# Two transformer layers on eight cores: the middle stage reordered, and every activation tile turned by TensorE

**Profiler page.** How to read it: one execution, slowest core, us unless ns; L and a number is a source line. 1 busy time by engine, 2 the same in 40 slices (tenths; PEclk the granted TensorE clock), 3 DMA queues, 4 the chain that set the end, 5 groups by cost and what they waited for, 6 DMA issues and landing times.

```text
span 3058.3 us, 58130 instructions; the slowest of 8 cores (3048.8 to 3058.3 us)
## 1 busy us (share of the span) xinstructions
PE 2804.0 (92%) x20426; PEld 1291.3 (42%) x20806; DVE 1375.5 (45%) x2336; ACT 1667.0 (55%) x1756; POOL 691.4 (23%) x1164
## 2 busy tenths in 40 slices
PE   6889998799999978878999989989989999999998
PEld 3434443344444433333444444444444444444433
DVE  2545577466566532242253262262252352442543
ACT  3343434244443457866647848758758658668210
POOL 2344546133333301020030040030030120220311
PEclk9999999899999999998999999999999999999999
DMA  8664868778756542738654544444554454353442
GB/s 159 163 175 135 188 142 175 155 174 174 173 142 149 130 136 77 182 104 192 173 150 152 163 142 158 153 150 140 146 164 156 125 180 146 120 184 123 115 141 90
DMA packets 357804, 458.40 MB, mean 150 GB/s; under 512 B 210832, under 2 KB 241552, under 8 KB 356368
## 3 DMA queue, kind: packets, MB, share of 16 engines
q1 hardware_dynamic: 340656, 414.81, 46.7%
q0 software_dynamic: 16864, 39.85, 9.0%
HBM read 361.25 MB, written 105.91 MB: 153 GB/s over the span
## 4 chain that ended last, share of the span: by engine, by line
PE 77%; DVE 7%; issue 5%; DMA 4%; ACT 3%; POOL 3%; SPq 1%; DVEq 0%; POOLq 0%; ACTq 0%
PE ps L1068 11%; PE ps L1354 11%; PE ps L1361 11%; PE ps L1372 9%; PE ps L1061 9%; PE ps L1318 8%; PE p_t L1334 5%; PE p_n L1334 4%; PE ps L1181 3%; PE ps L1106 3%; PE p_n L1061 2%; DVE c_o L1812 1%; ACT c_pt L1517 1%; DMA b_hx<-r_h 1%; DMA a_wkT<-l_wkT 1%
## 5 line engine op out<-in xcount | busy, mean ns | idle before, releaser
L1517 ACT ACTIVATE c_pt<-ps,negm 128x1024 bf16<-128x1024 f32 x1024 | 1081.3, 1113 | 361.0 <-PE ps L1320 360.9
L1354 PE MATMUL ps<-c_h,c_wg 128*128 128x512 bf16 x1383 | 334.6, 382 | 42.7 <-DMA c_h<-c_h 23.3
L1842 DVE SCALAR_TENSOR_TENSOR c_th<-c_th,ps 128x512 f32<-128x512 f32 x192 | 132.1, 688 | 518.6 <-ACT c_th L1530 518.6
L1318 PE MATMUL ps<-c_q,c_k 64*128 64x512 bf16 x1024 | 316.2, 384 | 49.9 <-ACT c_pt L1517 39.5
L1361 PE MATMUL ps<-c_h,c_wu 128*128 128x512 bf16 x1523 | 361.1, 379 | 0.7
L1372 PE MATMUL ps<-c_wd,c_hh 128*128 128x512 bf16 x1475 | 338.7, 380 | 16.3 <-DVE c_o L1806 10.3
L1320 PE MATMUL ps<-c_q,c_k 64*128 64x512 bf16 x1024 | 317.3, 385 | 0.0
L1334 PE MATMUL p_t<-c_v,c_pt 128*128 128x65 bf16 x4096 | 278.7, 196 | 24.3 <-DVE c_ar L1788 24.3
L1334 PEld LDWEIGHTS p_t<-c_v,c_pt 128*128 128x128 bf16 x4096 | 187.0, 98 | 220.1 <-issue 219.9
L1334 PE MATMUL p_n<-c_v,c_pt 128*128 128x65 bf16 x4096 | 272.6, 194 | 0.0
L277 POOL TENSOR_SCALAR c_pof<-c_pof 128x1 f32<-128x1 f32 x32 | 6.1, 192 | 1147.9 <-DVE c_pof L272 1147.9
(11 more groups left out here) (204 smaller groups left out, 3853.7 us busy)
## 6 DMA issues: line engine op xcount, KB each, us to landing
c_wg<-s_wg SPq DMA_DIRECT2D x192, 256.0 KB, 2.9
c_wu<-s_wu SPq DMA_DIRECT2D x192, 256.0 KB, 3.8
c_v<-s_v SPq DMA_DIRECT2D x64, 576.0 KB, 5.6
s_x<-r_xt SPq DMA_DIRECT2D x64, 512.0 KB, 5.1
c_k<-s_k SPq DMA_DIRECT2D x64, 512.0 KB, 4.4
r_xa<-x SPq DMA_DIRECT2D x32, 512.0 KB, 4.8
r_xt<-x SPq DMA_DIRECT2D x32, 512.0 KB, 4.1
r_xa<-s_x SPq DMA_DIRECT2D x32, 512.0 KB, 5.5
```

What stands on the lines that cost most here:

```text
L1318: mm(bank[:, 0:512], k_[0:64, tc * 128:(tc + 1) * 128], q_[0:64, :], start=True, stop=True, tile_position=(0, 0))
L1354: ins = mm(M.ab[0], M.wg[n % NW][:, dc * 128:(dc + 1) * 128], M.h3[:, dc * TG:(dc + 1) * TG], start=(dc == 0), stop=(dc == DC - 1))
L1517: do(M.pt[n % 4][:], M.pair[n % 2], AF.Exp, bias=M.negm[:, at:at + 1]).then_inc(S_.exp, 1)
L1842: e.scalar_tensor_tensor(M.cth[n % 2][:], M.cth[n % 2][:], 1.0, M.ab[0], op0=ALU.add, op1=ALU.mult).then_inc(S_.gate_ev, 1)
```

**Old kernel.**

- time, median of 3 runs (lowest, highest): 3055.63 us (3051.88, 3058.34)
- profiled execution, span of the slowest core: 3058.3 us
- spans of the eight cores: 3048.8 to 3058.3 us
- TensorE (PE) busy: 2804.0 us, 92%
- ScalarE (ACT) busy: 1667.0 us, 55%
- VectorE (DVE) busy: 1375.5 us, 45%
- chain that ended last: PE 77%, DVE 7%, issue 5%, DMA 4%, ACT 3%, POOL 3%
- DMA: 458.40 MB, mean 150 GB/s
- DMA transposes: 32 each of `b_hx`, `b_h`, `c_a`, `c_h`, 24 of `a_h0`; median 3.1 to 6.1 us to landing

**Task.**

```python
# 1: attention of one head; the value is scaled by the row sum of the softmax
A = softmax(tril(Q @ K.T) / sqrt(1024)); out = einsum('bqk,bql->bql', A, V)
# 2: feed-forward part with a shift by one token
xr = mu_r * x + (1 - mu_r) * x_prev;  xk = mu_k * x + (1 - mu_k) * x_prev
out = sigmoid(xr @ W_r.T) * (square(relu(xk @ W_k.T)) @ W_v.T)
# 3: attention of 16 heads of 64, no mask
A = gelu(softmax(Q @ K.T / 8) @ V);  out = x + A @ Wpost
# 4: gated feed-forward part, hidden width 3072, weights are integers / 127
out = (silu(x @ wg.T) * (x @ wu.T)) @ wd.T
```

**Patch.**

1. Order of the middle stage. The second sublayer runs ahead: the projections of group g come in two halves, `q_first` and `q_second`, after the second sublayer's groups 2g+1 and 2g+2. Only the projections of groups 0 to 3 (the first sequence) are in the middle stage; those of groups 4, 5 and 6 (72 chunks) run beside the first attention group, the 24 chunks of group 7 at the start of the second one. The second sublayer is finished before attention begins.
2. The turned tiles of x2 go to DRAM (`h_out`, 256 KB a tile) and come back as a group of 1 MB (`h2_in`) into one of two buffers.
3. No DMA transpose is left. The 24 other tiles of kind a, 32 of b and 32 of c are turned by TensorE into the bank `p_t` and copied out by ScalarE; the 32 tiles of the attention's result (`a_flip`) and the 32 of the last sublayer (`h3_flip`) are turned by TensorE into one of the two banks `ab`, which the chunks use too, and copied out by VectorE.

```diff
         def flip():
+            n = self.turn_n[kind, T]
+            if n:
+                self.until("flip", *self.turn_at[n - 1])
             if before is not None:
                 before()
             self.put("flip", kind, T)
-            if not by_dma(kind, T):
-                self.tick(1.1)
+            if kind == "c":
+                self.h_outs[n % 2] += 16
+                self.h_out[T] = n % 2, self.h_outs[n % 2]
+                self.after(2.0, lambda: self.put("h_out", T))
+            self.tick(0.5)
...
+    def q_first(self, g):
+        self.until("h2_in", g)
+        for ti in range(4):
+            self.v_tile(4 * g + ti)
+        for p in range(2):
+            self.qk(g, True, p)
+
+    def q_second(self, g):
+        for p in range(2, 4):
+            self.qk(g, True, p)
+        for p in range(4):
+            self.qk(g, False, p)
+        self.after(2.5, lambda: self.h2_in(g + 1 if g < 3 else 5))
+
     def middle(self):
         self.put("middle")
-        for G in range(7):
+        halves = [h for g in range(4) for h in ((self.q_first, g), (self.q_second, g))]
+        for G in range(8):
             for ti in range(4):
                 self.f_tile(4 * G + ti)
...
+            if G == 7:
+                break
             self.mix("r", G + 1, 2.3)
             for p in range(4):
                 self.keys(G + 1, p)
...
-            for ti in range(4):
-                self.v_tile(4 * G + ti)
-                if G < 6:
-                    self.after(1.0, lambda G=G, ti=ti: self.prep1(G + 2, ti))
...
+            if G == 0:
+                self.after(20.0, lambda: self.h2_in(0))
+            else:
+                half, g = halves[G - 1]
+                half(g)
+        self.put("wp_load")
+        self.after(20.0, lambda: self.h2_in(4))
+        self.q_first(3)
+        self.q_second(3)
+        self.put("prefetch")
+        for J in range(NK):
+            self.put("kvq", J)
+        self.bound(0)
         self.beside()
...
     def beside(self):
...
-            for p in range(4):
-                self.n_qk(6, is_q, p)
-        for T in range(28, 32):
-            self.n_f_tile(T)
-        for T in range(28, 32):
-            self.n_v_tile(T)
...
+        n, free = 0, 4
+        for G in (4, 5, 6):
+            for _ in self.projections(G):
+                n += 1
...
+                while self.n_att * (72 - free) < 64 * (n - free):
+                    self.go(1)
...
+    def gelu(self, G):
+
+        def flip(n):
+            if n % 4:
+                self.until("a_flip", n - 1)
+            self.turn_ab("a_flip", n)
+            self.put("a_flip", n)
+            self.tick(0.5)
+
+        self.put("gelu", G)
+        for ti in range(4):
+            self.after(2.6 + 2.0 * ti, lambda ti=ti: flip(4 * G + ti))
...
+    def first_ffn(self):
+
+        last = self.projections(7)
+        for _ in range(6):
+            next(last)
+            yield 0.0
+        self.until("a_flip", 3)
+        self.again(0)
+        for T in range(4):
+            if T == 3:
+                self.again(3)
+            for w in self.w_post(T, T < 2):
+                yield w
+                yield next(last)
+        yield from last
+        self.sums()
+        self.bound(1)
+        yield from self.gate_up(0)
...
+        elif step == "a_flip":
+            n, = k
+            b, who = P.ab["a_flip", n]
+            ab_free(pe, S_, who)
+            pe.wait_ge(S_.gelu, n + 1)
+            a = M.ar[:, n % 4 * D:(n % 4 + 1) * D]
+            for c in range(DC):
+                ins = nc.tensor.transpose(M.abt[b][:, c * 128:(c + 1) * 128], a[:, c * 128:(c + 1) * 128], M.ident[:])
+            ins.then_inc(S_.a_turned, 1)
...
             if G and pc == 0:
-                for ti in range(4):
-                    v.wait_ge(S_.a_turned[ti], 16 * G)
+                v.wait_ge(S_.a_turned, 4 * G)
...
-            if by_dma(kind, T):
-                sp.wait_ge(S_.normed, n + 1)
-                nc.sync.dma_start_transpose(out=dst, in_=M.h[n % 2][:]).then_inc(
-                    S_.d_turned[P.d_turn[kind, T][0]], 16)
+        elif step == "h_out":
+            T, = k
+            n = P.turn_n["c", T]
+            sp.wait_ge(S_.flipped, n + 1)
+            go(out=SCR["h"][T], in_=M.h[n % 2][:]).then_inc(S_.h_out[n % 2], 16)
+        elif step == "h2_in":
+            G, = k
+            for ti in range(4):
+                stored(sp, S_, P, 4 * G + ti)
...
+            go(out=h2_of(M, G)[:].rearrange("p (t e) -> p t e", e=D),
+               in_=SCR["h"][4 * G: 4 * G + 4].rearrange("t p e -> p t e")).then_inc(S_.h2_in, 16)
```

More of the change, by code:

```diff
@@ L74, in __init__ @@
         self.x2_in, self.x3_out = some("x2_in", 3), some("x3_out", 3)
-        self.w_in, self.turned3 = some("w_in", NW), some("turned3", 2)
+        self.w_in = some("w_in", NW)
         self.z_in, self.out = some("z_in", 2), some("out", 2)
@@ L86, in __init__ @@
         self.d_agg, self.d_fac = one("d_agg"), one("d_fac")
-        self.normed, self.turned, self.d_turned = one("normed"), one("turned"), some("d_turned", 2)
-        self.flip_act = one("flip_act")
+        self.normed, self.turned, self.h_out = one("normed"), one("turned"), some("h_out", 2)
+        self.h2_in = one("h2_in")
+        self.flipped = one("flipped")
         self.v0, self.v0_bias = one("v0"), one("v0_bias")
@@ L108, in __init__ @@
         self.score, self.exp, self.weigh, self.fin = one("score"), one("exp"), one("weigh"), one("fin")
-        self.a_turned = some("a_turned", 4)
+        self.a_turned, self.a_flipped = one("a_turned"), one("a_flipped")
+        self.h3_turned, self.h3_flipped = one("h3_turned"), one("h3_flipped")
         self.gelu, self.wp, self.wp_ev = one("gelu"), one("wp"), one("wp_ev")
@@ L184, in __init__ @@
         t2 = [sb("b_t4", D, BF16)]
+        top, self.off = self.off, e1 - 8 * KB
+        late = [sb(f"b_t{i}", D, BF16) for i in range(5, 9)]
+        self.off = top
         self.f_n, self.c_n = norm("b_post"), norm("b_pre2")
@@ L194, in __init__ @@
         t2_at = self.off
-        self.t2 = [sb(f"b_t{i}", D, BF16) for i in range(4)] + t2
+        self.t2 = [sb(f"b_t{i}", D, BF16) for i in range(4)] + t2 + late
         self.mu = sb("b_mu", 16, F32)
@@ L257, in psum @@
         self.acc = [p_t[:].bitcast(F32), p_n[:]]
+        self.abt = [ab.bitcast(BF16) for ab in self.ab]
         self.gb = [p_n[:], ps[:, 2048:2560], ps[:, 2560:3072]]
@@ L326, in t2_free @@
         return
-    if who[0] == "kh":
+    if who[0] == "middle":
+        w.wait_ge(sems.x2, 32)
+        for T in (30, 31):
+            stored(w, sems, P, T)
+    elif who[0] == "kh":
         w.wait_ge(sems.ka, who[1] + 1)
@@ L384, in ab_free @@
         w.wait_ge(sems.dn_ev, 2 * who[1] + who[2] + 1)
+    elif who[0] == "a_flip":
+        w.wait_ge(sems.a_flipped, who[1] + 1)
+    elif who[0] == "h3_flip":
+        w.wait_ge(sems.h3_flipped, who[1] + 1)
     elif who[0] == "gate":
@@ L404, in o_free, with stored, t2_sem, h2_of @@
         w.wait_ge(sems.x1, k - 3 + 8 + 1)
-def by_dma(kind, T):
-    return kind != "a" or T >= 8
 def turned(w, sems, P, kind, T):
-    if by_dma(kind, T):
[L415 to L418, removed]
+    w.wait_ge(sems.flipped, P.turn_n[kind, T] + 1)
+def stored(w, sems, P, T):
+    at, n = P.h_out[T]
+    w.wait_ge(sems.h_out[at], n)
+def t2_sem(sems, k):
+    return sems.t2_out[k if k < 5 else k - 5]
+def h2_of(M, G):
+    return M.h2[1 if G in (4, 6) else 0]
 def att_rows(M, T):
@@ L690, in piece @@
             self.until("flip", "b", 4 * G + 3)
+            self.mix_n[which, G, c] = len(self.mix_at)
+            self.mix_at.append((which, G, c))
             self.put("mix", which, G, c)
@@ L750, in f_post, with h2_in @@
         self.after(4.6, norm)
+    def h2_in(self, g):
+        for ti in range(4):
+            self.until("h_out", 4 * g + ti)
+        self.put("h2_in", g)
     def v_tile(self, T):
-        self.until("flip", "c", T)
         self.take_pair("v1", T)
@@ L795, in middle, with sums @@
                 self.keys(G + 1, p)
[L796 to L800, removed]
-            for ti in range(4):
-                self.v_tile(4 * G + ti)
-                if G < 6:
-                    self.after(1.0, lambda G=G, ti=ti: self.prep1(G + 2, ti))
-            if G == 6:
-                break
-            for p in range(4):
[L808 to L815, removed]
+            if G < 6:
+                for ti in range(4):
+                    self.after(1.0 + 4.2 * ti, lambda G=G, ti=ti: self.prep1(G + 2, ti))
+                self.after(22.0, lambda G=G: (self.until("flip", "b", 4 * G + 11), self.mix("k", G + 2, 2.2)))
+            if G == 0:
+                self.after(20.0, lambda: self.h2_in(0))
+            else:
+                half, g = halves[G - 1]
[8 more added lines that the diff above has]
+        self.bound(0)
         self.beside()
-    def deal(self):
-        self.tick(8 * U)
+    def sums(self):
         if self.sum_due is not None:
```

(201 more changed lines are left out.)

192 lines of the change are left out of this document (64 added, 128 removed).

**Forecast.** TensorE was taken as the bound almost everywhere. Turns 71 plus new waits 8, minus 55 of idle and slow-clock time and 33 of other waits, gave -9 us, so 3046 us; range 3008 to 3088 us, chances 0.47 faster, 0.15 same, 0.38 slower.

**After the run.** The edit cost 3.4% of the run time.

The change makes the kernel slower: its time is 1.0339 times that of the kernel before, 95% interval [1.0285, 1.0392]; the profiled execution took 3154.56 us, and its slowest core spans 3153.5 us against 3058.3 us. The median of all its runs, 3203.59 us, contains some in which one die had a lower granted clock; the ratios here leave such runs out.

What follows compares the result with a forecast made beforehand.

Steps and rivals of the forecast that it cites:

- new waits of 8 us: Attention and last sublayer: turned tiles share two banks with the chunks and must be copied out first, adding 8 us.
- strongest way to the other side: At about half of 152 turns TensorE waits 0.6 us for normalised tile or copy-out: some 45 us, about 3090 us.
- The turns themselves, 0.47 us each, 71 us in all: 152 tiles turned by TensorE at 0.47 us each add about 71 us, nearly all on the path.
- The gain of 55 us from 1100 to 1400 us: First attention group and start of second: moved projection chunks win back about 55 of 78 us idle and slow-clock time.
- The other waits, 33 us back: Waits for attention result's buffer, last sublayer's turned tile and first turned x2 shrink by together about 33 us.
- The 24.3 us for the attention result's buffer: Wait for the attention result's buffer, held by DMA transposes: 24.3 us, of which most was to go.
- The 13.5 us at the start of the middle stage: Wait for the first turned x2: most of its 13.5 us was to go.
- The DRAM round trip, put at nothing,: New stores and loads through DRAM replace transposes and are issued ahead, so they were to cost nothing.
- the middle stage by 600 to 700 us: Middle stage: TensorE 99% busy at full clock, so reordering alone gives nothing and each added TensorE instruction counts in full.

**Why the prediction was wrong.**

It said 3046 us, a little faster, with 3088 us as the upper bound; the measured ratio of 1.034 means some 100 us slower.

**The main cause.** The 64 tiles of the last stage (the attention's result and the last sublayer's input) were moved from DMA transposes to TensorE. That alone, put into the kernel before, made it 1.028 times as long; with that alone put back, the changed kernel took 0.998 of the time before. A group of the last stage takes 232.5 us instead of 219.9. Before, TensorE had waited for the DMA transposes of the last sublayer's input twice in the whole run, 23.3 us in all, and VectorE's hold on the attention result's buffer had cost it 24.3 us more. A turn by TensorE is a chain across two engines that take their work in order: VectorE normalises the tile of the last sublayer, TensorE turns it, VectorE copies the bank out, and only then can TensorE use that bank for a chunk. Six groups became 75 us longer than in the same kernel with these tiles turned by DMA: TensorE's idle time grew by 37 us, the turns themselves are about 21 us (an estimate from turns added without a partner), and some 16 us are other instructions of TensorE that took longer. No run moved the copies to another engine, so it stays open how much of the waiting is the copy itself (0.68 us a tile) and how much the order of VectorE's queue.

**The step that failed: new waits of 8 us.** In the changed kernel TensorE's waits for copies out of the two shared banks came to 46.4 us in the five largest rows (15.3 + 11.1 + 9.0 + 8.0 + 3.0), and its waits for last-stage tiles not yet normalised, which the sum had at nothing, to 32.5 us. The prediction named such waits as its strongest way to the other side, with 45 us for about half of the 152 turns and 3090 us, a time outside its own range; they came out larger, at 64 turns alone. In the trace a turn at 1820.49 us was copied out at 1825.80 us, since VectorE had other work ahead of the copy. Nor is it a matter of one badly placed step: with the turn of the last sublayer's input put 4.4 us later in the plan, the wait for the normalised tile vanished, VectorE's wait for the turned tile grew from 6.9 to 39.3 us in six groups, and the time stayed (1.0336).

**The turns themselves, 0.47 us each, 71 us in all.** The duration was about right: transposes added on TensorE without any partner add about 0.44 us of busy time each. What one costs on the path was read wrongly. In the last stage 64 such idle turns, which nobody has to copy out, cost 15 us (5 to 25 by the intervals), half of the 64 x 0.47 = 30 us, and doing each real turn twice cost nothing measurable in the time (1.0326; a group took 1.0 us more). TensorE's own time was the smaller part there; the hand-over was the larger.

**The gain of 55 us from 1100 to 1400 us.** This step was right in kind and about right in size: TensorE's idle time in the stretch fell from 62 to 15 us and the lowest granted clock rose from 0.85 to 0.94.

**The other waits, 33 us back.** Half wrong. The 24.3 us for the attention result's buffer did fall to 1.6 us. The 13.5 us at the start of the middle stage were put down to the DMA transpose as such, but that transpose, 20.91 us long, ran while the DMA engines were full (share 1.16). In the same place the changed kernel's store of a turned x2 tile took 23.63 us (share 1.00), and TensorE waited 20.4 us at a later turn. **The DRAM round trip, put at nothing,** is what met the jam there: a load may be issued ahead, a store holds its source buffer until it lands. The prediction had judged the middle stage by 600 to 700 us, where TensorE was 99% busy; the jam lies ahead of that.

**What the front of the kernel came to.** Up to the gelu of the second attention group the changed kernel lost 9.9 us: 41 us of 88 turns (88 x 0.47, an estimate) and 46.1 us of waits for tiles not yet normalised at them, the one behind the store among these, against the gain from 1100 to 1400 us and the wait of 13.5 us that went. That these nearly cancel was not foreseen. With the last stage's turns and 56 of the 88 others given back to DMA, the kernel was 0.997 of the time before; such waits were then 52.9 us, the longest of 25.6 us behind a DMA transpose of 26.03 us in the same jam. So the reordering with the DRAM round trip is worth little as long as the middle stage begins in the jam. What it would be worth without the jam was not tried.

The Trainium skill (VectorE: DVE Perf Modes, Rules for kernel authors) advises turning a 128x128 block on TensorE where a PSUM destination is acceptable, and by DMA otherwise. Here PSUM was available, and in the last stage DMA was better, by 86 us in 3057: the measurement decides.

**What to carry to other kernels.**

Before moving a transfer's work onto a busy engine, count the hand-overs, not only the instructions. Here a DMA transpose of about 3 us that was seldom waited for was cheaper than 0.45 us of TensorE that has to meet VectorE in two queues that are both in order. Price it by an experiment that leaves the work in and takes the partner away (idle turns into a bank that is overwritten anyway), and by one that doubles the work; if both move the time far less than the change did, the cost is in the hand-over. Then compare idle and busy time over the same work, as part of such a cost can stand in the trace as instructions that took longer. And ask of a wait for a DMA whether the transfer was slow by its kind or by the traffic around it: here a store and two DMA transposes, in three kernels, each took 20 to 26 us at the start of the middle stage with the DMA engines full, so another kind of transfer did not help.

**What the runs showed of the hardware.**

The same VectorE instruction took 0.79 us in one place and 2.75 us in another (L1918, a tensor by two scalars, 128x1024):

```profile
1837.62 0.79 DVE L1918 TENSOR_SCALAR c_h<-c_x,c_pre 128x1024 bf16<-128x1024 f32 x1
...
1849.95 2.75 DVE L1918 TENSOR_SCALAR c_h<-c_x,c_pre 128x1024 bf16<-128x1024 f32 x1 [1.29 <-POOL c_pre L293]
```

In the kernel before, the same instruction took 0.81 to 2.89 us, so the long ones are not new. Of its sister at L1906 the trace shows what ran beside it when it was long: GpSimd adding two tensors.

```profile
1576.60 2.35 POOL L2055 TENSOR_TENSOR c_z<-c_z,c_o 128x1024 f32<-128x1024 f32 x1
1576.74 2.75 DVE L1906 TENSOR_SCALAR c_o<-c_o,c_pop 128x1024 f32<-128x1024 f32 x1 [0.63 <-POOL c_pop L293]
```

VectorE started 0.14 us after GpSimd and ended 0.54 us after it. The Trainium skill (SBUF — State Buffer, Who interferes with whom) says that a VectorE instruction in a two-port mode, which a tensor by scalars can enter, contends with GpSimd for a shared pair of ports, and that the one which comes second blocks while the other holds them; these two rows fit that, and no run here took GpSimd away to prove it. Such long instructions stand in VectorE's queue ahead of the copies that TensorE waits for.
